# A software-pipelined transpose behind the scan, and a small attention step moved from VectorE to GpSimd

### What is the reference?

```python
h = tokens                                     # patches @ W.T + b, two class rows, positions
# layer 0, behind the recurrent scan: group norm, bonus, gate, output projection
o = rwkv7_scan(r, log_w, k, v, -kk, kk * a)
o_flat = group_norm(o) * gn_weight + gn_bias + bonus
h = h + (o_flat * g) @ W_o
h = h + ffn0(layernorm(h))                     # two ternary matrices
# layer 1: attention over the 38 tokens of an image, 16 heads
scores = q @ k.T / 4
keep = (scores >= 19th largest of its row) & (scores >= thr)
attn = softmax(where(keep, scores, -inf))
h = h + (attn @ v) @ Wo.T + bo
h = h + top1_experts(layernorm(h)) + shared_mlp(layernorm(h))
```

### What was edited?

Behind the scan, `attn_out` is split. TensorE transposes tile j+1 before it projects tile j, instead of transposing and projecting one tile after the other. In attention the scaled maximum `nb` of image n+1 is computed by GpSimd, between `mask_q(n + 2)` and `mask_p(n)`, and no longer by VectorE, and three of VectorE's fillers are gone: those at the second MAX8 round, the second MATCH_REPLACE8 round and the third MAX8 round. The filler of the very first image, where there is no mask to compute, stays.

```diff
--- before.py
+++ after.py
@@ -710,7 +710,7 @@
                     scan_out(8, (t - 36) * 8, (t - 35) * 8)
             scan_out(9, 0, HD)
 
-            def attn_out(j):
+            def turn_y(j):
                 pe.wait_ge(y_ready, j + 1)
                 if j >= 2:
                     pe.wait_ge(yT_ready, j - 1)
@@ -718,13 +718,18 @@
                     ins = nc.tensor.transpose(ps(1 + j % 2, 256 + k * P, 256 + (k + 1) * P),
                                               xn_tok[:, j, k * P:(k + 1) * P], ident[:])
                 ins.then_inc(yT_mm, 1)
+
+            def attn_out(j):
                 pe.wait_ge(yT_ready, j + 1)
                 if j >= 2:
                     pe.wait_ge(h_ready, NT + j - 1)
                 layer(ps(3 + j % 2, 0, D), lambda k: xnT[:, k, B + j * P:B + (j + 1) * P],
                       lambda k: w4[:, 3, k], KD).then_inc(wo_mm, 1)
 
-            for j in range(NT):
+            turn_y(0)
+            for j in range(NT):
+                if j + 1 < NT:
+                    turn_y(j + 1)
                 attn_out(j)
             pe.wait_ge(g_ready, NT)
             for j in range(NT):
@@ -1562,22 +1567,18 @@
                     ins = v.max(mx[:, s, i, 0:8], sc[i])
                 ins.then_inc(top_step, 1)
                 done(1)
-                v.tensor_scalar(nb[:, s], mx[:, s, :, 0], -0.25, None, ALU.mult).then_inc(nb_ready, 1)
                 for i in range(5):
                     ins = v.match_replace(without8[:, i], mx[:, s, i, 0:8], sc[i], NEG)
                 ins.then_inc(top_step, 1)
                 done(2)
-                plain()
                 for i in range(5):
                     ins = v.max(mx[:, s, i, 8:16], without8[:, i])
                 ins.then_inc(top_step, 1)
                 done(3)
-                plain()
                 for i in range(5):
                     ins = v.match_replace(without16[:, i], mx[:, s, i, 8:16], without8[:, i], NEG)
                 ins.then_inc(top_step, 1)
                 done(4)
-                plain()
                 for i in range(5):
                     ins = v.max(mx[:, s, i, 16:24], without16[:, i])
                 ins.then_inc(top_step, 1)
@@ -1812,10 +1813,20 @@
                 g.tensor_tensor(pm[:, group % 2, :, b * T:(b + 1) * T], ex[:, s], keep[:, s], ALU.mult)\
                     .then_inc(pm_ready, 1)
 
+            def shift(n):
+                s = n % 2
+                pool.wait_ge(top_step, 6 * n + 1)
+                if n >= 2:
+                    pool.wait_ge(exp_ready, n - 1)
+                g.tensor_scalar(nb[:, s], mx[:, s, :, 0], -0.25, None, ALU.mult).then_inc(nb_ready, 1)
+
             mask_q(0)
             mask_q(1)
+            shift(0)
             for n in range(B):
                 mask_q(n + 2)
+                if n + 1 < B:
+                    shift(n + 1)
                 mask_p(n)
 
             for j in range(NT):
```

### What did one profiled run look like?

How to read it: one execution, slowest core, us unless ns; L and a number is a source line. 1 busy time by engine, 2 the same in 40 slices (tenths; PEclk the granted TensorE clock), 3 DMA queues, 4 the chain that set the end, 5 groups by cost and what they waited for, 6 DMA issues and landing times. The chain is left out here.

```text
span 544.4 us, 7336 instructions
## 1 busy us (share of the span) xinstructions
PE 466.3 (86%) x2348; PEld 336.0 (62%) x2348; DVE 325.6 (60%) x1232; ACT 132.7 (24%) x356; POOL 175.1 (32%) x190
## 2 busy tenths in 40 slices
PE   3974688989989995799978988895798999999996
PEld 2753245546545564454764778884555678989884
DVE  0277899999999879764481599999241511000102
ACT  1124123113121223352202533333204011212110
POOL 0106466676788756200131233331020120000003
PEclk9978699999999997699997855555555899999999
DMA  8922740301213002900019300000000022999003
GB/s 250 391 84 41 204 141 1 116 2 60 76 57 83 1 19 76 388 17 0 0 50 372 121 10 10 9 10 9 3 0 0 11 82 63 316 310 341 27 19 100
DMA packets 46130, 52.70 MB, mean 97 GB/s; under 512 B 19175, under 2 KB 39505, under 8 KB 45100
## 3 DMA queue, kind: packets, MB, share of 16 engines
q1 hardware_dynamic: 44076, 49.61, 29.0%
q0 software_dynamic: 480, 1.31, 0.9%
q10 hardware_dynamic: 1536, 1.31, 0.8%
HBM read 44.42 MB, written 9.90 MB: 100 GB/s over the span
## 5 line engine op out<-in xcount | busy, mean ns | idle before, releaser
L527 PE MATMUL psum<-r 128*128 128x80 f32 (+2 forms) x432 | 69.7, 319 | 0.7 <-ACT r L1116 0.7
L1763 POOL TENSOR_TENSOR sr<-r 128x512 f32<-128x512 f32 x38 | 48.8, 1284 | 44.1 <-DVE r L1389 44.1
L527 PEld LDWEIGHTS psum<-r 128*128 128x128 f32 (+1 forms) x432 | 57.0, 183 | 7.9 <-ACT r L1116 1.1
L1660 DVE TENSOR_TENSOR r<-r,psum 128x320 f32<-128x320 f32 x16 | 7.8, 488 | 76.7 <-ACT r L1214 76.7
L650 PE MATMUL psum<-r,ident 128*128 128x512 f32 x76 | 43.1, 650 | 11.7 <-POOL r L1751 11.6
L654 PE MATMUL psum<-r,ident 128*128 128x512 f32 x76 | 42.5, 641 | 10.5 <-DVE r L1376 10.0
L665 PEld LDWEIGHTS psum<-sr,ident 128*128 128x128 f32 x320 | 40.1, 192 | 8.9 <-issue 7.4
L801 PE MATMUL psum<-r 128*128 128x38 f32 x192 | 39.4, 382 | 4.0 <-POOL r L1802 3.2
L665 PE MATMUL psum<-sr,ident 128*128 128x128 f32 (+1 forms) x320 | 42.1, 277 | 0.5 <-POOL sr L1763 0.5
L801 PEld LDWEIGHTS psum<-r 128*128 128x128 f32 x192 | 37.4, 296 | 6.5 <-POOL r L1802 5.1
L1751 POOL TENSOR_TENSOR r<-r 128x512 f32<-128x512 f32 x38 | 40.1, 1057 | 0.0
(11 more groups left out here) (242 smaller groups left out, 844.3 us busy)
## 6 DMA issues: line engine op xcount, KB each, us to landing
r<-in_gate_up SPq DMA_DIRECT2D x8, 1024.0 KB, 6.2
r<-in_down SPq DMA_DIRECT2D x12, 512.0 KB, 8.8
packed_dram<-r SPq DMA_DIRECT2D x4, 768.0 KB, 3.2
r<-packed_dram SPq DMA_DIRECT2D x3, 768.0 KB, 5.2
xs_dram<-in_zero SPq DMA_DIRECT2D x16, 128.0 KB, 2.6
w1t<-in_gate_up SPq DMA_DIRECT2D x2, 1024.0 KB, 7.2
sr<-in_down SPq DMA_DIRECT2D x4, 512.0 KB, 9.2
w2t<-in_gate_up SPq DMA_DIRECT2D x2, 1024.0 KB, 8.7
```

What stands on the lines that cost most here:

```text
L527: ins = mm(dst, lhs(k), rhs(k), start=(k == 0), stop=(k == chunks - 1))
L1763: g.tensor_tensor(dst, s4(state[t % 2]), along_i(tcol(t, PR)), ALU.mult).then_inc(sr_ready, 1)
```

### How long did it take before?

| | value |
|---|---|
| time, median of 3 runs | 547.81 us (546.43 to 549.57) |
| profiled execution, its own time | 546.24 us |
| profiled execution, span | 544.4 us |
| granted TensorE clock, mean | 0.853 |
| TensorE busy | 466.3 us, 86% |
| VectorE busy | 325.6 us, 60% |
| ScalarE busy | 132.7 us, 24% |
| GpSimd busy | 175.1 us, 32% |
| projection behind the scan | 214.66 to 228.76 us of the span |
| attention, image 1 to the last image's top-k | 308.78 to 379.80 us of the span |

### What did the forecast say?

It took the waits for ScalarE's copy to bound TensorE behind the scan, and VectorE's chain, 4.46 us an image, to bound attention. Sum: 547.8 - 0.7 - 1.5 = 545.6 us, range 542.5 to 549.0.

### Did it help?

| | before | after |
|---|---|---|
| time, median of 20 executions each | 546.65 us (545.65 to 549.93) | 544.08 us (541.18 to 546.49) |
| profiled execution, its own time | 546.24 us | 545.51 us |
| profiled execution, span | 544.4 us | 543.7 us |
| granted TensorE clock, mean | 0.853 | 0.858 |

The account below looks back on a forecast made before the run.

Parts of the forecast that it names:

- 0.7 us for the reorder: Behind the scan: waits for ScalarE's copy at tiles 3 and 4 go, 0.9 us, counted as 0.7 us.
- 1.5 us for attention: Attention on VectorE: match load starts 0.12 us earlier; 0.10 us an image net over fifteen images, 1.5 us.
- The fillers are free: Attention on VectorE: fillers look nearly free; three may give 0.02 us each, or cost as much.
- The way to the other side: Attention: without fillers four held starts cost 0.08 us each, 3 us over fifteen images, about 550.1 us; chance of slower 0.16.
- GpSimd and TensorE's later scores: Attention: GpSimd gets about 0.3 us more an image, mask some 0.8 us later; scores ready over 2 us ahead, nothing counted.
- two waits of 0.47 us: TensorE behind the scan: idle waits for ScalarE's copy at tiles 3 and 4 go with the next tile transposed first, 0.9 us.
- an earlier rise may take or double part of the gain: Behind the scan: an earlier clock rise may take or double part of the 0.9 us of waits; no size given.

### Why was the prediction right in direction and mostly in size?

The prediction was 545.6 us, 2.2 us below before, from 0.7 us for the reorder and 1.5 us for attention. Measured by the ratio, the change gives 3.1 us (2.1 to 4.1); the medians are 546.65 and 544.08 us, 2.6 apart, so 1.2 us of the time that was named came from three runs of before whose median, 547.8, lay high. What the traces put down to instructions is 1.75 us in attention and 1.05 us behind the scan, 2.8 together.

**The main cause is one instruction less on VectorE in each image of attention: 1.75 us.** VectorE's top-k is the chain that attention waits for. The scaled maximum stood in it between a MAX8 round and the first match load, and its going to GpSimd let the load start 0.11 us sooner. With the maximum moved and nothing else, 14 images took 65.15 us and not 66.64, and the kernel 1.1 us less (0.2 to 2.1); with the fillers out too, 65.00 us. Over fifteen images the whole part is 1.75 us where the prediction had 1.5: it took 0.10 us an image, and it is 0.116.

**The fillers are free, as predicted.** With them out and the maximum left on VectorE, the ratio was 1.0004 (0.9986 to 1.0021) and three of them together were worth 0.009 us an image. The way to the other side, held starts of MAX8 and match instructions at 0.08 us each, did not come, and would have cost 3 us: a MAX8 round takes 0.60 us with a wait directly ahead of it and 0.59 with the filler between.

**GpSimd and TensorE's later scores cost nothing, as predicted.** GpSimd takes 0.23 us for the scaled maximum (the estimate was 0.3) and masks the probabilities right behind it; before the scaled maximum it had waited 2.39 us for VectorE. TensorE's work for three images is the same, 13.15 us of a period of 14.27 where it was 13.17 of 14.61, all at the low clock; the prediction had read 13.5, and so the room left for VectorE as smaller than it is.

**The term that was mis-sized is the reorder.** The prediction counted two waits of 0.47 us for ScalarE's copy of a transpose and took 0.7 us of them, because the transposes and copies behind would follow TensorE's order. The second of the two waits was 0.53 us, and the discount was not borne out. With the reorder alone the feed-forward started 2.0 us sooner and the kernel took 1.6 us less (0.3 to 3.1). What the instructions give is about 1.05 us. With unread matmuls added in TensorE's waits, in the kernel before and in the kernel after alike, the clock fell at the same place in both, and from the scan to the feed-forward they took 26.65 and 25.60 us. Without them the old order took 26.64 us and the new one 25.57, in two kernels whose clock rose by 220 us and fell at 222. The other 0.9 us goes with TensorE's clock: with the old order and the same instructions this stretch took 27.57 us in one execution, with the clock at 1.2 GHz until 226 us, and 26.64 in the one that rose by 220. What joins the two is VectorE, which must add each product to the residual. With the old order it waited for the last two products, 1.31 and 0.48 us at the low clock and 0.57 and 0.27 us with the earlier rise; with the new order it waited for neither, whether the clock stayed up until 228 us or fell at 222. So an execution in which the old order meets the low clock leaves more to win, 2.0 us between the two traces; how long the new order takes with the clock low until 226 us no trace shows. The prediction had written that an earlier rise may take or double part of the gain, and put no number on it.

**What the clock gives it also takes.** In the profiled execution of after TensorE was at 1.00 from 220 us and at 0.50 from 230 to 234 us, behind waits in which it was busy 0.44 us of 2. The feed-forward's first eight matmuls then took 4.64 us and not 2.43, and of a lead of 1.95 us at its start nothing was left at attention, which began at 287.49 us against 287.21. With the reorder alone the fall came before the feed-forward and the lead stayed (attention at 285.19). The old order isn't spared: with attention's part alone the feed-forward took 55.90 us, where before took 54.54 and after 56.77. Of twenty executions of after, five took 541.2 to 542.5 us with a mean granted clock of 0.863 to 0.866, and fifteen 543.4 to 546.5 us with 0.857 or 0.858. The Trainium skill, "TensorE: Matmul & The Clock Gate", Part 1, says that "the default state is throttled, and activity releases the throttle", and that the place of the change varies from run to run with the same kernel. Behind the scan the traces agree with both: with the old order and the same instructions up to there the rise came between 218 and 220 us in one execution and between 226 and 228 in another, and 16 matmuls that nothing reads, begun where TensorE had waited for 4.6 us, kept the clock at 1.00 from 208 to 220 us. At the output projections they don't: in after TensorE was busy from 390 to 406 us without a gap, and the clock stayed at 0.50.

**What stays open** is 1.3 us of attention's part. Alone it measured 3.1 us (1.9 to 4.3; the medians are 2.3 apart) where its instructions give 1.75. The maximum alone measured 1.1 and the fillers alone nothing, so the excess isn't a property of an instruction that a trace shows; it may be the clock's timing further on (nine of 35 executions of before took 548.1 to 550.7 us, eight of them with a mean granted clock of 0.844 to 0.848; none of the attention part's twelve took over 545.9 or had under 0.854), but no run showed where it changes. Nor do the parts' gains add in the measured times: 1.6 and 3.1 us alone, 3.1 together, each uncertain by over 1 us.

### What carries over to other kernels?

On an engine whose instruction list is the chain, one small instruction is worth the gap that it opens in that list, here 0.11 us for one recorded at 0.20; count start to start, and move it to an engine that is idle there, if its consumer has slack. When a wait is taken out of TensorE's list, price the stretch behind it at both clock levels and say where the clock may fall next: a lead won at 2.4 GHz can be paid back in the next block. Small differences near a clock fall need many executions, and one profile doesn't stand for them.

### What did the hardware show that was not expected?

A one-column memset between a semaphore wait and a MAX8 costs VectorE 0.003 us (three of them 0.009 us an image), though its record is 0.06 us long. The Trainium skill, "VectorE: DVE Perf Modes", Rules for kernel authors, advises to keep down the number of instructions and not of semaphores; the scaled maximum bears it out (0.11 us an image), the three fillers, instructions too, hardly do.

Matmuls that nothing reads, 29 in all, made the kernel after faster by some 4 us more (539.89 us in four executions, and a ratio to before of 0.9877 against 0.9943). And being busy did not always raise the clock: with the output projections TensorE was busy for 16 us on end at 0.50 (windows of after):

```profile
390.00:398.00 8.00, 8.00 (x17) 4.21 (x16) 2.69 (x9) 1.09 (x2) 1.15 (x2) 0.50 0.00 0
398.00:406.00 8.00, 8.00 (x17) 4.08 (x16) 3.47 (x12) 0.00 (x0) 1.37 (x3) 0.50 0.00 0
```
